# Linear attention with a gated mix: k alone divided by both norms, and the second head's lo part made on VectorE

### Which function is being tuned?

```python
def _fastmax_causal_p1(q, k, v):
    qn = jnp.max(jnp.linalg.norm(q, axis=-1), axis=-1)[..., None, None]
    kn = jnp.max(jnp.linalg.norm(k, axis=-1), axis=-1)[..., None, None]
    q = q / qn
    k = k / kn
    kv = jnp.cumsum(k[..., :, None] * v[..., None, :], axis=2)
    num = jnp.cumsum(v, axis=2) + jnp.einsum('bhnd,bhnde->bhne', q, kv)
    ksum = jnp.cumsum(k, axis=2)
    den = jnp.arange(1, n + 1) + jnp.einsum('bhnd,bhnd->bhn', q, ksum)
    return num / den[..., None]

xn = _layernorm(x)
s = attention(xn) @ Wo.T + bo
g = silu(ffn(xn))            # ffn: silu(gate) * up, then down
x = x + s * g
```

### What was edited?

q is multiplied by a power of two for each head, made once at the start from the squares of Wq; k is multiplied by the inverse root of the product of both squared norms, with q's power of two taken into account. VectorE makes w_lo of the second head in every turn, where GpSimd made it in all but the last two. The orders of work on VectorE, ScalarE and GpSimd within a turn change, and the set-up work is spread anew.

```diff
             def scale_q(n):
-                act.wait_ge(norm_inv_ready, n + 1)
+                act.wait_ge(head_scale_ready, 1)
...
-                act.activation(q_hi[:, n % 3], q_bank(n), ACT.Copy, scale=norm_inv[:, 0:1]).then_inc(q_hi_ready, 1)
+                act.activation(q_hi[:, n % 3], q_bank(n), ACT.Copy, scale=head_col[:, n % NP:n % NP + 1]).then_inc(q_hi_ready, 1)
             def scale_k(n):
+                act.wait_ge(norm_inv_ready, n + 1)
...
 # ScalarE, one turn
-                    if t in (2, 4, 6):
-                        hidden_hi(b, t // 2 - 1)
                     copy_weights(u, 0)
                     copy_state(u)
+                    if more:
+                        scale_q(n)
...
                     copy_weights(u, 1)
                     if more:
-                        scale_q(n)
                         scale_k(n)
...
+                    if t in (2, 4, 6):
+                        hidden_hi(b, t // 2 - 1)
 # GpSimd
             def invert_norms(n):
-                pool.wait_ge(norm_sq_ready, n + 1)
+                pool.wait_ge(norm_prod_ready, n + 1)
...
-                pool.tensor_tensor(norm_inv[:, :], norm_sq[:, :], minus_half[:, 0:2], ALU.pow)\
+                pool.tensor_tensor(norm_inv[:, :], norm_prod[:, :], minus_half[:, 0:1], ALU.pow)\
...
                     split_weights(u, 0)
                     if u + 2 < PAIRS:
                         invert_norms(u + 2)
-                        split_weights(u, 1)
+                    if t == 0 and not last:
+                        ln_rstd_of(b + 1)
                     if t == 0 and not first:
                         scale_gate(b - 1)
...
-                    if t == 6 and b + 2 < NB:
-                        ln_rstd_of(b + 2)
 # VectorE
-            def split_last_weights(u):
+            def split_second_weights(u):
                 dve.wait_ge(w_hi_ready[1], u + 1)
                 dve.wait_ge(o_ps, 2 * u)
                 dve.tensor_tensor(w_lo[:, 1], weights[:, 1], w_hi[:, 1], ALU.subtract).then_inc(w_lo_ready[1], 1)
...
                     .then_inc(norm_sq_ready, 1)
+                dve.wait_ge(norm_sq_ready, n + 1)
+                if some(n):
+                    dve.wait_ge(norm_inv_ready, n)
+                dve.scalar_tensor_tensor(out=norm_prod[:, :], in0=norm_sq[:, 0:1],
+                                         scalar=head_scale_sq[:, n % NP:n % NP + 1], in1=norm_sq[:, 1:2],
+                                         op0=ALU.mult, op1=ALU.mult).then_inc(norm_prod_ready, 1)
...
-                    if t == (1 if first else 0) and not last:
+                    if t == 0 and not last:
+                        ln_moments(b + 1)
+                    if t == 1 and not last:
                         ln_apply(b + 1)
...
                     make_weights(u, 1)
                     split_state(u)
-                    if not more:
-                        split_last_weights(u)
                     if more:
                         norms_of_heads(n)
+                        split_q(n)
                     if t < 4:
                         split_values(1, t, NP * b + 5 + t, b_x[:, :])
                     elif not last:
                         split_values(0, t - 4, NP * b + 5 + t, b_x[:, :])
                     if t in (4, 5) and b + 2 < NB:
                         ln_statistics(b + 2, range(2 * t - 8, 2 * t - 6))
-                    if t == 6 and b + 2 < NB:
-                        ln_moments(b + 2)
+                    split_second_weights(u)
...
                     if more:
-                        split_q(n)
                         split_k(n)
```

More of the change, by code:

```diff
@@ L19 @@
 DEQUANT = 1.0 / 127.0
-X_SCALE = 64.0
+X_LOG = 6
+X_SCALE = 2.0 ** X_LOG
 QK_LOG = 14
@@ L26 @@
 O_LOG = 8
-Q_SCALE = 64.0
-K_SCALE = 4.0
-W_SCALE = Q_SCALE * K_SCALE
+Q_LOG = 2
+W_SCALE = 256.0
 def build(nc, X, WqT, WkT, WvT, WoT, bo, WgT, WuT, WdT, out):
@@ L84, in build @@
         qk_scale = sb("qk_scale", [P, 2], I32)
+        q_rows = sb("q_rows", [P, NP], BF16)
+        head_sq = sb("head_sq", [P, NP])
+        head_exp = sb("head_exp", [P, NP], I32)
+        head_biased = sb("head_biased", [P, NP], I32)
+        head_half = sb("head_half", [P, NP], I32)
+        head_log = sb("head_log", [P, NP], I32)
+        head_scale = sb("head_scale", [P, NP], I32)
+        head_scale_sq = sb("head_scale_sq", [P, NP])
         wv_sq = sb("wv_sq", [P, HD], BF16)
@@ L108, in build @@
         ones_b = sb("ones_b", [P, P], BF16)
+        head_ones = sb("head_ones", [P, P], BF16)
         silu_first = sb("silu_first", [P, 1])
@@ L166, in build @@
         norm_sq = sb("norm_sq", [P, 2])
-        norm_inv = sb("norm_inv", [P, 2])
+        norm_prod = sb("norm_prod", [P, 1])
+        norm_inv = sb("norm_inv", [P, 1])
         rden = sb("rden", [P, 2, C, 1])
@@ L212, in build @@
         qk_scale_ready = sem("qk_scale_ready")
+        head_ones_ready = sem("head_ones_ready")
+        q_rows_ps = sem("q_rows_ps")
+        q_rows_ready = sem("q_rows_ready")
+        head_sq_ps = sem("head_sq_ps")
+        head_step = sem("head_step")
+        head_scale_ready = sem("head_scale_ready")
         row_sq_ps = sem("row_sq_ps")
@@ L268, in build @@
         norm_sq_ready = sem("norm_sq_ready")
+        norm_prod_ready = sem("norm_prod_ready")
         norm_inv_ready = sem("norm_inv_ready")
@@ L412, in _ @@
             pool.memset(before_chunk[:, :, :], 0.0).then_inc(zero_fill, 1)
-            pool.wait_ge(zero_fill, 6)
+            pool.memset(head_ones[:, :], 0.0).then_inc(zero_fill, 1)
+            pool.wait_ge(zero_fill, 7)
             pool.affine_select(out=ident[:, :], in_=ident[:, :], compare_op=ALU.not_equal, fill=1.0, base=0,
@@ L468, in _ @@
                 pool.memset(head_sum[h * DH:(h + 1) * DH, h:h + 1], 1.0).then_inc(pool_const, 1)
+                pool.wait_ge(pool_const, 3 + h)
+                pool.memset(head_ones[h * DH:(h + 1) * DH, h * DH:(h + 1) * DH], 1.0).then_inc(head_ones_ready, 1)
+            pool.wait_ge(head_ones_ready, 2)
             for g in range(4):
@@ L471, in _ @@
                 pool.wait_ge(pool_const, 4 + 3 * g)
-                pool.memset(norm_pick[quadrant, g:g + 1], (Q_SCALE if g < 2 else K_SCALE) ** -2)\
+                pool.memset(norm_pick[quadrant, g:g + 1], 1.0 if g < 2 else W_SCALE ** -2)\
                     .then_inc(pool_const, 1)
@@ L513, in _ @@
                     (wd_p[1][:, :, :], wd[:, :, :], wd_p[0][:, :, :].bitcast(F32)))):
[L514 to L517, removed]
                 pool.wait_ge(ffn_hi_ready, i + 1)
                 pool.tensor_tensor(lo, w, hi, ALU.subtract).then_inc(ffn_lo_ready, 1)
-            ln_rstd_of(1)
+            invert_norms(0)
+            pool.wait_ge(wv_hi_ready, 2)
+            pool.tensor_tensor(wv_p[1][:, halves[1]], wv_s[:, halves[1]], wv_p[0][:, halves[1]], ALU.subtract)\
+                .then_inc(wv_lo_ready, 1)
+            invert_norms(1)
             pool.wait_ge(wo_in, 32)
@@ L529, in body @@
                     u = b * NP + t
[L530 to L534, removed]
                     if t in (3, 5, 7):
@@ L571, in x_of, with q_weights, k_weights @@
                 return (x_hi[b % 2][:, :], x_lo[b % 2][:, :])
-            def qk_weights(half):
+            def q_weights(half):
                 pe.wait_ge(wq_hi_ready, half)
                 pe.wait_ge(wq_lo_ready, half)
+            def k_weights(half):
                 pe.wait_ge(wk_hi_ready, half)
@@ L588, in project_qk @@
                 t = n % NP
+                if n in (0, 4):
+                    q_weights(1 if n == 0 else 2)
                 if some(n - 1):
@@ L593, in project_qk @@
                     norms(0)
+                    pe.wait_ge(wv_scaled, 2)
+                if n in (0, 4):
+                    k_weights(1 if n == 0 else 2)
                 if some(n - 1):
@@ L749, in _, with spread_scale @@
                 mm.then_inc(qk_sq_ps, 1)
+            pe.wait_ge(scale_step, 1)
+            for t in range(NP):
+                mm = pe.matmul(b_y[:, NP + t:NP + t + 1], wq_sq[:, t * P:(t + 1) * P], ones_b[:, 0:1], start=True, stop=True,
+                               skip_group_check=True)
+            mm.then_inc(q_rows_ps, 1)
             pe.wait_ge(pool_const, CONSTS)
-            for i in range(2):
+            def spread_scale(i):
                 pe.wait_ge(diag_ready, i + 1)
@@ L755, in _ @@
                     .then_inc(down_ps, 1)
+            spread_scale(0)
             x_turned(0)
-            qk_weights(1)
             project_qk(0)
-            pe.wait_ge(wv_scaled, 2)
+            spread_scale(1)
+            pe.wait_ge(q_rows_ready, 1)
+            pe.wait_ge(head_ones_ready, 2)
+            pe.matmul(b_y[:, 2 * NP:3 * NP], head_ones[:, :], q_rows[:, :], start=True, stop=True,
+                      skip_group_check=True).then_inc(head_sq_ps, 1)
+            pe.wait_ge(wv_scaled, 1)
             project_qk(1)
-            sum_xn(0)
             spread_norms(0)
@@ L765, in _ @@
```

(90 more changed lines are left out.)

### What did one profiled run look like?

The page is one execution under the profiler, slowest core; times in us unless marked ns, Lnnn a source line. Parts: engine busy times, 40 slices in busy tenths (PEclk is TensorE's granted clock), DMA queues, the critical chain, the costliest instruction groups (busy, mean ns, idle before and its releaser), DMA issues.

```text
span 1017.3 us, 38200 instructions
## 1 busy us (share of the span) xinstructions
PE 953.9 (94%) x15054; PEld 565.1 (56%) x15054; DVE 807.7 (79%) x1818; ACT 736.9 (72%) x1345; POOL 652.4 (64%) x663
## 2 busy tenths in 40 slices
PE   5799999999999999999999999999999999999995
PEld 1355555655555555555555555555555555555553
DVE  6888787887878788787887878788787878877774
ACT  5677777767777677777767777776777777777772
POOL 6575766666765665766666766666766666666563
PEclk9999999999999999999999999999999999999999
DMA  4243453645535363353535345353353525444242
GB/s 137 35 77 64 72 97 60 107 58 91 81 64 99 61 104 64 68 101 61 107 58 103 69 66 101 62 102 61 77 96 62 104 60 103 65 71 91 60 87 46
DMA packets 288818, 80.18 MB, mean 79 GB/s; under 512 B 262016, under 2 KB 288256, under 8 KB 288640
## 3 DMA queue, kind: packets, MB, share of 16 engines
q1 hardware_dynamic: 288640, 77.73, 42.9%
HBM read 11.08 MB, written 4.19 MB: 15 GB/s over the span
## 4 chain that ended last, share of the span: by engine, by line
POOL 57%; issue 38%; DVE 2%; PE 1%; POOLq 0%; ACT 0%; DMA 0%; ACTq 0%; DVEq 0%
POOL w_lo L434 24%; POOL o_lo L440 14%; POOL norm_inv L427 8%; POOL hid_lo L445 6%; POOL xs_lo L453 2%; POOL ln_rstd L421 2%; POOL gate_up L460 2%; DMA x_in<-X 0%; POOLq L433 0%; POOL wo_lo L551 0%; POOL wo_s L523 0%; POOL head_rows L476 0%; PE b_n L609 0%; DVE down_diag L1226 0%; POOL wo_t L532 0%
## 5 line engine op out<-in xcount | busy, mean ns | idle before, releaser
L440 POOL TENSOR_TENSOR o_lo<-o,o_hi 128x512 f16<-128x512 f32 x127 | 147.5, 1161 | 304.2 <-ACT o_hi L919 304.2
L434 POOL TENSOR_TENSOR w_lo<-weights,w_hi 128x512 f16<-128x512 f32 x254 | 293.9, 1157 | 12.7 <-ACT w_hi L906 10.9
L1116 DVE SCALAR_TENSOR_TENSOR weights<-b_s,causal 128x512 f32<-128x512 f32 x256 | 176.7, 691 | 53.3 <-PE b_s L642 51.4
L906 ACT ACTIVATE w_hi<-weights 128x512 f16<-128x512 f32 x256 | 160.3, 626 | 48.1 <-DVE weights L1116 47.6
L1150 DVE SCALAR_TENSOR_TENSOR q_lo<-b_q,norm_inv,q_hi 128x512 f16<-128x512 f32 x127 | 95.2, 749 | 67.4 <-ACT q_hi L887 67.3
L875 ACT ACTIVATE q_sq<-b_q 128x512 f32<-128x512 f32 x127 | 75.8, 597 | 97.5 <-PE b_q L565 97.5
L670 PE MATMUL b_s<-v_hi,w_hi 128*128 128x66 f16 x1024 | 120.7, 195 | 7.5 <-POOL w_lo L434 3.5
L670 PEld LDWEIGHTS b_s<-v_hi,w_hi 128*128 128x128 f16 x1024 | 93.3, 97 | 54.7 <-POOL w_lo L434 37.1
L1106 DVE SCALAR_TENSOR_TENSOR v_lo<-b_x,v_hi 128x512 f16<-128x512 f32 x126 | 87.1, 692 | 41.7 <-ACT v_hi L899 41.6
L670 PE MATMUL b_s<-v_lo,w_hi 128*128 128x66 f16 x1024 | 119.8, 194 | 0.0
L670 PE MATMUL b_s<-v_hi,w_lo 128*128 128x66 f16 x1024 | 118.9, 193 | 0.0
(11 more groups left out here) (234 smaller groups left out, 2939.1 us busy)
## 6 DMA issues: line engine op xcount, KB each, us to landing
x_in<-X SPq DMA_DIRECT2D x16, 256.0 KB, 4.1
x_res<-X SPq DMA_DIRECT2D x16, 256.0 KB, 3.3
out<-out_sb SPq DMA_DIRECT2D x16, 256.0 KB, 2.7
k_tok<-k_hi SPq DMA_TRANSPOSE x128, 2.3
k_tok<-k_lo SPq DMA_TRANSPOSE x128, 2.4
oT_hi<-o_hi SPq DMA_TRANSPOSE x127, 2.5
oT_lo<-o_lo SPq DMA_TRANSPOSE x127, 2.8
wv<-WvT SPq DMA_DIRECT2D x1, 512.0 KB, 3.7
```

The lines of the kernel that those rows point to most:

```text
L434: pool.tensor_tensor(w_lo[:, h], weights[:, h], w_hi[:, h], ALU.subtract).then_inc(w_lo_ready[h], 1)
L440: pool.tensor_tensor(o_lo[:, u % 2], o[:, u % 2], o_hi[:, u % 2], ALU.subtract)\
L906: act.activation(w_hi[:, h], weights[:, h], ACT.Copy).then_inc(w_hi_ready[h], 1)
L1116: dve.scalar_tensor_tensor(out=weights[:, h], in0=b_s_both[:, h].rearrange("p (c q) -> p c q", c=C), scalar=W_SCALE, in1=causal_all, op0=A ...
```

### How long did it take before?

| what | before |
|---|---|
| median of 3 runs | 1020.01 us (1018.84 to 1020.35) |
| profiled execution: its time, its span | 1019.02 us, 1017.3 us |
| PE (TensorE matmul) busy | 953.9 us, 94% |
| DVE (VectorE) busy | 807.7 us, 79% |
| ACT (ScalarE) busy | 736.9 us, 72% |
| POOL (GpSimd) busy | 652.4 us, 64% |
| chain of waits, by engine | POOL 57%, issue 38%, DVE 2%, PE 1% |

### What was expected?

The length of one turn of the loop over 128 head pairs was taken to bound the kernel. 1020 us less 9 (11 us from moved statistics steps, 2 us back for a collision) gave 1011 us, 8 in 10 between 998 and 1030.

### What happened to the run time?

Faster: a run takes 0.81% less time than it did.

The changed kernel takes 1011.06 us, as the median of its runs (1009.52 to 1013.28), beside 1019.42 us of the kernel before (1018.64 to 1020.35): a ratio of 0.9919, with a 95% interval of 0.9897 to 0.9941. It is about 8 us faster. The profiled execution's span is 1007.8 us, where it was 1017.3 us.

The account below looks back on a forecast made before the run.

Parts of the forecast that it names:

- The turn with the mean and variance steps: Loop turn with these steps between v_lo and q_lo, 8.18 us: moving them behind o gives about 0.8 us, 14 times.
- Norm_inv and the second lo part leave GpSimd's chain: Ordinary loop turn: both leave that chain, but the lo part is ready 4.65 to 5.0 us in, no earlier.
- ordinary turns gain almost nothing: Loop turns without extra row statistics: 7.3 us each, against 7.36 us read from the profile before.
- VectorE's queue becomes the chain: Ordinary turn after norm_sq, 2.27 us in: small product 0.35, q_lo and v_lo 0.67 each, then the second lo part.
- 0.15 us more in the two turns with extra statistics: The two turns per batch with extra row statistics: each 0.15 us longer than before.
- A collision in the first turn of each batch: First turn of each batch: a collision with GpSimd's work on the gate, costing some 2 us.
- Ordinary and statistics turns about cancel: Whole loop: ordinary turns and the turns with extra row statistics about offset each other.
- the start is neutral: Start of the kernel, ahead of the loop: about no change in time.
- The rival, 1.01 us for the lo part in most turns: VectorE's second lo part: 0.33 us on about 100 turns brings 33 us back, near 1042 us; chance of slower 0.28.

### Why was the prediction right?

The forecast was 1011 us, and the kernel took 1011.06 us. The main cause of the gain is the one that carried the forecast: seven small row-statistics steps have left a place in the loop's turn 6 where the first of them, 0.16 us of work, waited 1 us for GpSimd. Two runs show it. With only these steps moved to where the change puts them, and all else as before, the kernel took 1003.56 us, a ratio of 0.9853. With the steps only one operation earlier in the same turn, it took 1005.74 us, a ratio of 0.9865. All the rest of the change, with q's power of two and VectorE's lo part, made the kernel slower without that move: 1025.42 us, a ratio of 1.0071.

- **The turn with the mean and variance steps: about 0.8 us in 14 batches, 11 us.** Right: turn 6 went from 8.12 to 7.34 us, 10.9 us. The forecast priced the whole turn and did not say why the first step was so long; the runs part the wait for GpSimd from the steps' own time. In the kernel before, VectorE would have idled there for q_hi, so the steps themselves were nearly free, and the wait for GpSimd was the whole price: one operation earlier, turn 6 takes 7.27 us. In the changed kernel VectorE has no such idle time, and the steps, put back, cost their own 0.69 us although nothing collides.
- **Norm_inv and the second lo part leave GpSimd's chain, but ordinary turns gain almost nothing.** Right, and for the reason that was given: the second lo part comes no earlier. It was forecast for 4.65 to 5.0 us into the turn; it is ready at 4.36 to 4.50 us before and at 4.54 to 4.57 us after (4.95 us in the turns with extra statistics). TensorE's wait for k_lo went from 28.8 us in the run to about 2.5, its wait for the lo part grew from about 41 to 60 us, and turn 1 took 7.26 and 7.27 us. That the arrival of the lo part sets those turns is shown by cutting it to a quarter: it came 0.4 us earlier, turns 0, 1, 5 and 6 lost 0.32 to 0.38 us, and the kernel took 987.84 us. A shorter queue on VectorE alone would not have done it for turns 0 and 1: with the lo part on GpSimd the queue was 0.68 us shorter and they stayed at 7.27 us. That VectorE's queue becomes the chain is half right: its lo part is what TensorE waits for, and from there to the next scores TensorE's own work follows without a wait; the chain of the kernel after is 67% TensorE and 25% VectorE. The 7.36 us that the forecast read as an ordinary turn were a turn t = 5, with extra statistics; its 7.3 us fit turns 0 and 1 (7.29 and 7.27 us) and not turns 2 and 3 (7.44 and 7.41 us).
- **0.15 us more in the two turns with extra statistics.** Right in size: 0.14 and 0.13 us (0.15 and 0.23 us if a turn is cut from its first weights to the next, as the forecast cut it). For turn 5 the lo part behind 0.4 us of statistics on VectorE explains it (it ends at 4.95 us there): with the lo part on GpSimd, turn 5 falls to 7.26 us. For turn 4 it does not: it stays at 7.57 us so, and at 7.55 us with a quarter of the lo part, with TensorE shown waiting for no other engine in 13 and 12 of 14 such turns (batches 1 to 14). The lo part on VectorE costs about 6 us in all: the changed kernel without it took 1004.03 us.
- **A collision in the first turn of each batch, 2 us.** Wrong here, though the collision is real. Turn 0 became 0.20 us shorter. In 14 of 15 batches VectorE's lo part takes 0.68 us beside GpSimd's work on the gate: GpSimd's power for the row deviation, moved to this turn, runs first, so the gate's product begins only when the subtraction is under way. In the last batch, which has no such power, the product is first and the subtraction takes 0.99 us. With the statistics and the power put back it takes 0.98 or 0.99 us in all 15, and turn 0 is 0.31 us longer, 4.7 us in all: that is the term, and more than its 2 us, which this placing avoids.
- **Ordinary and statistics turns about cancel; the start is neutral.** They did not cancel: ordinary turns gave nothing to set against the 4 us of turns 4 and 5, and turn 7, in which TensorE waits for no other engine, took 0.14 us more, 2 us that were not foreseen. The first batch, start included, gave 1 us. So the forecast's sum of -11 + 2 = -9 us met a measured -10.9 - 3.0 + 6.0 - 1.0 = -9 us, in which the 6 us that these turns cost, and that were not forecast, are set off by turn 0, which was 5 us better than forecast, and by the first batch's 1 us. That the total came out within 0.1 us is luck.
- **The rival, 1.01 us for the lo part in most turns.** It did not happen: the median is 0.675 us. The two long ones in the kernel before stood beside a GpSimd subtraction, as was supposed.

What stays open: why turns 4 and 7 are longer in every kernel with q's power of two (7.53 to 7.57 and 8.29 to 8.30 us beside at most 7.39 and 8.17). These kernels also share ScalarE's new order of work and the new set-up, and no run parts the three. Some of it is only the cut of the turns: from weights to weights turn 7 takes 8.29 us before and 8.31 us after, turn 3 goes from 7.47 to 7.31 us and turn 4 from 7.48 to 7.63 us, while the sum over a batch is the same by either cut. Open too is why turn 0 stays at 7.48 us with the statistics moved alone.

### What carries over to other kernels?

Where a tiny operation takes several times its normal length in the rows, look at what the other engine does at that moment before moving large work between engines: here one line moved past one operation was worth 13 us, more than the whole change. Moving work off the engine that the chain names gained nothing where the product arrived no earlier at the engine that waits; compare the arrival times, and cut the suspected operation short to see whether it sets the loop. A change of several parts should be timed part by part: here one part gained 15 us and the rest lost 7.

### What did the runs show of the hardware?

A VectorE tensor_tensor with both inputs in SBUF waits for a GpSimd tensor_tensor on 128x512 elements that is under way, to its end: 0.16 us of work became 1.17 us, or 0.42 us, as much as was left of the GpSimd operation. It did so in all 14 turns of the kernel before and in all 14 of the kernel with the steps one operation earlier (0.37 to 0.43 us there). The Trainium skill's page "SBUF — State Buffer", section "Who interferes with whom", says that a VectorE instruction with two SBUF inputs contends with a GpSimd instruction that reads SBUF. The same page of the Trainium skill says in its section "SBUF: two separate sides" that whoever starts first gets the shared ports for its whole instruction. These rows agree with both.

It was unexpected that a long GpSimd operation on few elements does not block (the profile's spans on GpSimd are rough). In a turn t = 0 of the kernel after, VectorE's and GpSimd's timelines:

```profile
526.71 0.68 DVE L1160 TENSOR_TENSOR w_lo<-weights,w_hi 128x512 f16<-128x512 f32 x1
```

```profile
526.12 1.02 POOL L439 TENSOR_TENSOR ln_rstd<-ln_var,minus_half 128x4 f32<-128x4 f32 x1
527.11 1.18 POOL L478 TENSOR_TENSOR gate_up<-gate,out_up 128x512 f32<-128x512 f32 x1
```

VectorE's subtraction starts 0.43 us before the end of a GpSimd power that lasts 1.02 us, and takes its usual 0.68 us; so it is in all 14 turns t = 0 with such a power. Here the "whole instruction" of this page of the Trainium skill and the measurement differ, and the measurement decides: the power reads four elements a partition from each input, and did not hold VectorE up. Why is not shown. The gate's product, which starts 0.28 us before the subtraction ends, takes 1.18 us; where the row statistics were put back, it began first, took 1.04 us, and the subtraction beside it was the slower one:

```profile
537.29 0.98 DVE L1161 TENSOR_TENSOR w_lo<-weights,w_hi 128x512 f16<-128x512 f32 x1
```

```profile
536.69 1.04 POOL L478 TENSOR_TENSOR gate_up<-gate,out_up 128x512 f32<-128x512 f32 x1
```

This subtraction ends 0.54 us after the product and not its own 0.68 us, so the wait ended some 0.1 us before the end that the profile shows for GpSimd.
